# Four statistics slots for the gated outputs, later mixes and keys, and an earlier last gate in the closing stage of a four-layer kernel

## The chip, the cores and the metric

The kernel runs on one core of a Trainium2 chip. The core has five engines that work beside each other and meet at semaphores: TensorE (PE, matrix products and transposes, weight loads PEld), VectorE (DVE), ScalarE (ACT), GpSimd (POOL) and SyncE (SP, which issues DMAs). Each engine executes its own queue strictly in order. The metric is the device time of one execution in microseconds (us).

## The reference

The input x is (8, 512, 128): eight batches of 512 tokens with 128 channels. Four layers follow, each as x = x + layernorm(layer(layernorm(x))):

```
layer 1: full attention, 16 heads of 8
layer 2: mixture of experts, top 2 of 8, hidden 512, gelu
layer 3: causal attention with rope, 16 query heads, 4 key/value heads of 8
layer 4: x_prev = x shifted by one token (zero for the first)
         xr = mu_r * x + (1 - mu_r) * x_prev
         xk = mu_k * x + (1 - mu_k) * x_prev
         out = sigmoid(xr @ W_r.T) * (square(relu(xk @ W_k.T)) @ W_v.T)
```

The change touches layer 4 alone, and its place beside the last steps of layer 3.

## The kernel before

Everything is worked batch by batch: tiles hold 128 channels or tokens on the partitions and 512 elements in the free dimension (T = 512, as NT = 4 blocks of 128). Attention is a pipeline of steps: step b attends batch b (of 0 to 7), finishes batch b - 1 (output product, layernorm, residual) and computes, eight units ahead, the row maxima of the scores. A step has 16 units: four groups of four heads, and in each the four key tiles t = 0 to 3. Every engine walks through the same list of (step, unit); `run_steps` calls for each unit first `unit(b, u)`, the attention's share of that engine, and then `after(b, u)`, in which the work of other layers is hung in. Since a queue is in order, the place in this list is the only schedule: an instruction that waits holds up all behind it on its engine.

In unit (b, u) TensorE computes scores for the maxima of unit u + 8 (`score`, L591), transposed scores of unit u (`score_t`, L553) with the causal masks, the product of probabilities and values of the unit before (`values`, L536), and at most one "misc" item in the PSUM bank PM: a transpose or projection, by the table CAUSAL_MISC, and the shifts xs0 to xs6 of layer 4 by the table SHIFTS (xs1 at (6, 11), xs2 at (6, 15), xs3 at (7, 2), xs4 at (7, 7), xs5 at (7, 11), xs6 at (7, 13)). PM is one bank: the next item waits until the last was read. ScalarE takes the exponentials (L720) and copies most items out of PM (L668, L689, L694). VectorE takes the maxima (L785; score banks come in two pairs), reads item oT1 (L818, L823) and item "out" (L876) at the start of the next unit, and computes the layernorm statistics (L251, L260). The units with t = 2 and 3 are narrow, with one turn of scores and not two. In step 7 there is no batch 8, so scores for maxima end with unit 7.

Layer 4 for batch b goes: `input_stats` (VectorE), `input_rstd` and `input_normal` (GpSimd; for batches 6 and 7 `input_normal` is VectorE's), the transposes xs (TensorE, L519; L1585 for batch 7), the copy into one of two tiles XS (ScalarE, L689 or L1592), `difference` (GpSimd, L1606), `mix` (VectorE, L1612, two instructions of 128x512), `key` (TensorE, L1621), `key_relu` (ScalarE, L1628), `key_square` (GpSimd, L1632), `receptance` (TensorE, L1645), `gate_of` (ScalarE sigmoid, L1651), `value` (TensorE, L1660), `gated` (VectorE product, L1667), `output_stats` (VectorE), `output_rstd` (GpSimd, power L286 and product L1688), `output_normal` (ScalarE, L1694, four of 128x128), `output_add` (GpSimd, L1701), and the store of the batch (SyncE, L1980, in the order of the batches). For batch 7 `last_rstd` and `last_add` (VectorE, L291 and L1710) take the place of the last three.

Two things tie these together. The copy of xs of batch b waits for mix b - 2, since XS has two tiles. And the output statistics use two slots of `stat`, `mv`, `ve`, `rstd` and NM in turn, so that `output_stats` of batch b waits for `output_normal` of batch b - 2:

```
            slot = OUT_SLOT[b % 2]
            v.wait_ge(f_gated, b + 1)
            if b >= 2:
                v.wait_ge(f_ln2, b - 1)
```

Which unit carries which part is written out by hand in STATS_IN, DIFFERENCES and MIXES and in `mix_tensor`, `mix_scalar`, `mix_gpsimd` and `mix_vector`; the order behind the last unit stands in `end_tensor`, `end_scalar`, `end_gpsimd` and `end_vector`. There `unit(NB, u)` are the shares of the attention's last finish: on ScalarE unit 0 copies the last values (L701) and unit 3 the attention output XOT (L694); on TensorE unit 0 transposes it (item oT3), unit 3 is item xoT and unit 4 item "out"; on VectorE unit 1 reads oT3, unit 5 copies "out", and unit 9 is add_output (normalise Y, L291, and add it to x, L462); on GpSimd unit 7 is its power.

## Time and profile before

| what | us |
|---|---|
| median of three runs | 1077.12 (1075.23 to 1078.97) |
| the profiled execution | 1076.38 |
| its span | 1074.6 |
| PE busy | 902.7 (84%) |
| DVE busy | 851.9 (79%) |
| ACT busy | 690.3 (64%) |
| POOL busy | 606.7 (56%) |

The span is the time from the first to the last recorded event of the profiled execution; the shares are parts of it. A matmul's end is modelled and matmuls overlap, so a busy TensorE is not one at its peak. "Idle before" in a timeline names what the engine waited for longest. The granted clock of TensorE (PEclk) is 1.00 at 2.4 GHz and 0.50 at 1.2 GHz.

### The profile page before, as it was taken

The page shows a single profiled execution, that of the slowest core. Times are in us where ns is not written, and L with a number is a line of the kernel's source. Part 1 is how long each engine was busy: PE and PEld are TensorE (multiplying, and loading weights), DVE is VectorE, ACT ScalarE, POOL GpSimd, SP SyncE. Part 2 cuts the span into 40 slices and gives each one's busy share as a digit, 9 for nine tenths or more (in the row PEclk, how much of TensorE's full clock was granted, in tenths as well). Part 3 has the DMA queues.
Part 4 walks back from the last instruction along what each step waited for, and adds up shares of the span by engine and source line. Part 5 has one row for each costly group of instructions (what it writes and reads, how often), then busy time and mean ns, then how long its engine had stood idle before and what let it go on. Part 6 is the DMA issues. An engine that isn't in the chain of part 4 may idle for free.

```text
span 1074.6 us, 20245 instructions
## 1 busy us (share of the span) xinstructions
PE 902.7 (84%) x7105; PEld 436.3 (41%) x7105; DVE 851.9 (79%) x1772; ACT 690.3 (64%) x1330; POOL 606.7 (56%) x747
## 2 busy tenths in 40 slices
PE   1699999999999999824999987789899999979871
PEld 0122323232332322213888765344454454445361
DVE  5788888989989898243878988769989989787666
ACT  1278887878778777603777762456666666756644
POOL 1324263858676462553125475758778775675345
PEclk9999999999999999756999998679999999998986
DMA  7464462728272712403788774224124123120002
GB/s 207 96 194 139 148 162 115 203 108 237 93 222 100 211 58 102 145 20 102 233 247 262 229 234 115 75 44 103 45 60 103 44 61 83 40 46 3 2 10 69
DMA packets 86925, 128.11 MB, mean 119 GB/s; under 512 B 12324, under 2 KB 59684, under 8 KB 85796
## 3 DMA queue, kind: packets, MB, share of 16 engines
q1 hardware_dynamic: 82728, 118.42, 38.0%
q0 software_dynamic: 4096, 8.40, 2.7%
q8 instruction: 57, 0.93, 0.4%
q14 instruction: 44, 0.36, 0.1%
HBM read 64.13 MB, written 62.13 MB: 117 GB/s over the span
## 4 chain that ended last, share of the span: by engine, by line
PE 34%; DVE 11%; POOL 6%; issue 2%; ACT 1%; DMA 1%; SPq 0%; POOLq 0%; DVEq 0%; ACTq 0%
PE PV L536 5%; PE PS L591 5%; PE PS L1276 4%; PE PS L1278 3%; PE PS L1277 3%; DVE MX L785 3%; PE PS L553 2%; PE PM L478 2%; DVE YM L291 2%; PE PS L567 1%; DVE stat L251 1%; PE PV L1287 1%; DVE HL L1399 1%; PE PV L1317 1%; POOL XNS L291 1%
## 5 line engine op out<-in xcount | busy, mean ns | idle before, releaser
L785 DVE TENSOR_REDUCE MX<-PS 128x2 f32<-128x1024 f32 (+2 forms) x448 | 503.6, 1138 | 94.4 <-PE PS L591 44.1
L720 ACT ACTIVATE arena<-PS 128x512 f32<-128x512 f32 (+1 forms) x896 | 459.1, 565 | 153.0 <-PE PS L557 68.6
L591 PE MATMUL PS<-ops 48*128 48x512 bf16 (+3 forms) x1024 | 288.9, 360 | 50.7 <-DVE MX L785 32.0
L536 PE MATMUL PV<-arena,VO 128*32 128x512 f32 (+3 forms) x2048 | 243.8, 549 | 1.2 <-ACT arena L720 1.2
L557 PE MATMUL PS<-ops 50*128 50x512 bf16 x512 | 169.0, 387 | 12.2 <-ACT arena L720 11.3
L591 PEld LDWEIGHTS PS<-ops 48*128 48x128 bf16 x1024 | 71.8, 96 | 255.7 <-issue 158.1
L553 PE MATMUL PS<-ops 50*128 50x512 bf16 (+1 forms) x384 | 125.5, 370 | 3.7 <-ACT arena L720 2.4
L1399 DVE TENSOR_TENSOR HL<-H,HH 128x512 fp32r<-128x512 f32 x92 | 70.5, 766 | 21.0 <-ACT HH L1343 19.3
L272 POOL TENSOR_TENSOR ve<-mv,eps 128x4 f32<-128x4 f32 x47 | 13.7, 291 | 129.5 <-DVE mv L260 129.2
L1376 POOL TENSOR_TENSOR ZL<-ZF,ZH 128x512 fp32r<-128x512 f32 x23 | 30.2, 1313 | 86.1 <-ACT ZH L1357 82.4
L1152 POOL DMA_INDIRECT grouped_rows<-ZB,SLOT x64 | 63.3, 989 | 19.5 <-issue 18.0
L557 PEld LDWEIGHTS PS<-ops 50*128 50x128 bf16 x512 | 39.7, 93 | 73.1 <-ACT arena L720 59.0
L567 PE MATMUL PS<-W 64*128 64x128 bf16 x512 | 67.8, 225 | 0.0
L1339 ACT ACTIVATE H<-PS,PARAMS 128x512 f32<-128x512 f32 x92 | 60.9, 694 | 9.4 <-PE PS L1278 8.7
L536 PEld LDWEIGHTS PV<-arena,VO 128*32 128x32 f32 x2048 | 41.0, 109 | 48.9 <-issue 36.3
L444 POOL TENSOR_TENSOR SPL<-QS,zero 128x512 bf16<-128x512 f32 (+1 forms) x30 | 31.6, 1054 | 47.5 <-ACT QS L676 42.9
L609 PE MATMUL PS<-W 64*128 64x64 bf16 x512 | 55.8, 201 | 0.0
L1508 POOL DMA_INDIRECT YG<-grouped_rows,SLOT x48 | 46.3, 964 | 14.4 <-issue 13.0
L275 POOL TENSOR_TENSOR rstd<-ve,minus_half 128x4 f32<-128x4 f32 x47 | 49.1, 1044 | 3.7
L609 PEld LDWEIGHTS PS<-W 64*128 64x128 bf16 x512 | 44.9, 103 | 10.5 <-issue 3.7
L567 PEld LDWEIGHTS PS<-W 64*128 64x128 bf16 x512 | 45.1, 99 | 5.3 <-issue 1.0
L1108 POOL TENSOR_TENSOR GAP<-TOPS 128x4 f32<-128x4 f32 x8 | 1.6, 201 | 78.4 <-DVE SELS L1053 78.4
(192 smaller groups left out, 1718.9 us busy)
## 6 DMA issues: line engine op xcount, KB each, us to landing
WB<-expert_weights SPq DMA_DIRECT2D x46, 512.0 KB, 4.8
grouped_rows<-RT SPq DMA_DIRECT2D x80, 256.0 KB, 2.7
ops<-scratch_q SPq DMA_DIRECT2D x64, 192.0 KB, 5.0
expert_weights<-WST SPq DMA_DIRECT2D x8, 1024.0 KB, 7.3
scratch_q<-SPL SPq DMA_DIRECT2D x16, 384.0 KB, 2.6
ops<-scratch_k SPq DMA_DIRECT2D x32, 192.0 KB, 4.3
ZTK<-grouped_rows SPq DMA_DIRECT2D x23, 256.0 KB, 4.4
grouped_rows<-YOUT SPq DMA_DIRECT2D x23, 256.0 KB, 4.0
```

What stands on the lines that cost most here:

```text
L275: pool.tensor_tensor(rstd[:, slot, :], ve[:, slot, :], minus_half[:, :].to_broadcast([128, NT]), ALU.pow).then_inc(chain, 1)
L536: m = pe.matmul(PV[32 * j:32 * j + 32, q0(t):T], values_of(b, t, g, j), P[:, u % 4, j, q0(t):T], start=(t == 0 and g % 2 == 0), stop=(t == ...
L553: return pe.matmul(ONE_B[j][:, 0:2 * (last - first)], KO[r, b % 2, g, tile], QO[r, b % 2, g * HG // 2:(g + 1) * HG // 2, first:last], star ...
L557: return pe.matmul(ONE_B[j][:, :], KO[r, b % 2, keys_at(h), tile], QO[r, b % 2, h // 2, :], start=True, stop=True)
L567: return pe.matmul(dst[:, :, at:at + TILE_ROWS], CAUSAL[r, 1, piece, :], CAUSAL[r, 0, piece, at:at + TILE_ROWS].unsqueeze(1).to_broadcast( ...
L591: m = pe.matmul(bank[:, at:at + keys(i)], QO[r, b % 2, h // 2, i * 128:(i + 1) * 128], KO[r, b % 2, keys_at(h), 0:keys(i)], start=at == 0, ...
L609: return pe.matmul(bank[:, first:first + TILE_ROWS], CAUSAL[r, 2, piece, :], eye, start=False, stop=piece == 1)
L720: nc.scalar.activation(dst, src, ACT.Exp).then_inc(S["p_ready"], 1)
L785: nc.vector.tensor_reduce(mx, src, AX.X, ALU.max).then_inc(S["a_free"], 1)
L1152: pool.indirect_dma_start(RS, bass.IndirectOffsetOnAxis(ap=SLOT[:, n, k, i:i + 1], axis=0), ZB[:, n % 3, i, :], None).then_inc(r_scattered ...
L1339: nc.scalar.activation(H[:, k, :], hidden_bank(k), ACT.Gelu, bias=bias1(n, k)).then_inc(e_h, 1)
L1399: nc.vector.tensor_tensor(HL[:, n % 2, k, :], H[:, k, :], HH[:, n % 2, k, :].bitcast(F32), ALU.subtract).then_inc(e_hl, 1)
```

## The change

The statistics get seven slots and NM four, and the outputs of batches 0 to 6 use four of them in turn, so that `output_stats` waits for `output_normal` of batch b - 4. The mixes 0 to 4 move to later units: from (6, 10), (6, 13), (7, 1), (7, 4), (7, 9) to (6, 13), (6, 15), (7, 5), (7, 9), (7, 11); mix 5 moves from (7, 13) to (7, 14), mix 6 stays. Their differences stay where they were. Units 9 to 15 of step 7 carry the keys 0, 1, 2 in every second unit and not the keys 0 to 5, with their relus and squares one and two units behind; receptance 0 moves from unit 13 to 12, receptance 1 stays at 14. Keys 3 to 6 follow in the closing orders, which are rewritten on all four engines: on VectorE the gate product and the statistics of batch 7 stand ahead of the output statistics of batches 4 to 6, and `last_add` ahead of those of 5 and 6.

```diff
@@ -161,14 +161,14 @@
         R = sb("R", [128, RN])
         ident_b = sb("ident_b", [128, 128], BF16)
         rope_t = sb("rope_t", [128, NT, 2, D // 2])
-        stat = sb("stat", [128, 5, NT, 8])
-        mv = sb("mv", [128, 5, NT, 2])
-        ve = sb("ve", [128, 5, NT])
-        rstd = sb("rstd", [128, 5, NT])
+        stat = sb("stat", [128, 7, NT, 8])
+        mv = sb("mv", [128, 7, NT, 2])
+        ve = sb("ve", [128, 7, NT])
+        rstd = sb("rstd", [128, 7, NT])
         eps5 = sb("eps5", [128, 1])
         eps6 = sb("eps6", [128, 1])
         minus_half = sb("minus_half", [128, 1])
-        NM = sb("NM", [128, 2, 2, NT])
+        NM = sb("NM", [128, 2, 4, NT])
         QO = ops[:, 0:2 * PAIRS * T].rearrange("p (c h t) -> p c h t", c=2, h=PAIRS)
         KO = ops[:, 2 * PAIRS * T:].rearrange("p (c h t) -> p c h t", c=2, h=PAIRS)
         P = arena[:, :].rearrange("p (r h t) -> p r h t", r=4, h=HG)
@@ -1545,7 +1545,7 @@
         XS = at("XS", [128, 2, T + 2], w_at + 4 * (NB + 2) * T)
         OUT_BANKS = ONE_B + [PV]
         LAST = NB - 1
-        IN_SLOT, OUT_SLOT = (4, PRE), (AGAIN, ROUTE)
+        IN_SLOT, OUT_SLOT = (4, PRE), (AGAIN, ROUTE, 5, 6)
         f_const, f_stats, f_rstd, f_ln, f_ln_v, f_xs_ps, f_xs, f_diff, f_mix, f_k_ps, f_k, f_k2, f_k2_last = (
             sem(n) for n in ("f_const", "f_stats", "f_rstd", "f_ln", "f_ln_v", "f_xs_ps", "f_xs", "f_diff", "f_mix",
                              "f_k_ps", "f_k", "f_k2", "f_k2_last"))
@@ -1672,27 +1672,27 @@
                 stats_of(v, 4, lambda i: XNS[:, b, i, :], l_stats2, 0)
                 add_eps(v, 4, 2, l_stats2)
                 return
-            slot = OUT_SLOT[b % 2]
+            slot = OUT_SLOT[b % 4]
             v.wait_ge(f_gated, b + 1)
-            if b >= 2:
-                v.wait_ge(f_ln2, b - 1)
+            if b >= 4:
+                v.wait_ge(f_ln2, b - 3)
             stats_of(v, slot, lambda i: XNS[:, b, i, :], f_stats2, b * 3)
             v.wait_ge(f_stats2, b * 3 + 2)
-            nc.vector.tensor_scalar(NM[:, 0, b % 2, :], mv[:, slot, :, 0], -1.0, 0.0, ALU.mult, ALU.add)
+            nc.vector.tensor_scalar(NM[:, 0, b % 4, :], mv[:, slot, :, 0], -1.0, 0.0, ALU.mult, ALU.add)
             add_eps(v, slot, b * 3 + 2, f_stats2)
 
         def output_rstd(pool, b):
-            slot = OUT_SLOT[b % 2]
+            slot = OUT_SLOT[b % 4]
             power(pool, slot, (b + 1) * 3, f_stats2, f_rstd2)
             pool.wait_ge(f_rstd2, b * 2 + 1)
-            pool.tensor_tensor(NM[:, 1, b % 2, :], NM[:, 0, b % 2, :], rstd[:, slot, :], ALU.mult).then_inc(f_rstd2, 1)
+            pool.tensor_tensor(NM[:, 1, b % 4, :], NM[:, 0, b % 4, :], rstd[:, slot, :], ALU.mult).then_inc(f_rstd2, 1)
 
         def output_normal(act, b):
-            slot = OUT_SLOT[b % 2]
+            slot = OUT_SLOT[b % 4]
             act.wait_ge(f_rstd2, (b + 1) * 2)
             for i in range(NT):
                 ins = nc.scalar.activation(XNS[:, b, i, :], XNS[:, b, i, :], ACT.Identity,
-                                           bias=NM[:, 1, b % 2, i:i + 1], scale=rstd[:, slot, i:i + 1])
+                                           bias=NM[:, 1, b % 4, i:i + 1], scale=rstd[:, slot, i:i + 1])
             ins.then_inc(f_ln2, 1)
 
         def output_add(pool, b):
@@ -1713,17 +1713,17 @@
                     (LAST, 10): 6}
         DIFFERENCES = {(NB - 2, 9): 0, (NB - 2, 12): 1, (LAST, 0): 2, (LAST, 3): 3, (LAST, 8): 4, (LAST, 12): 5,
                        (LAST, 14): 6}
-        MIXES = {(NB - 2, 10): 0, (NB - 2, 13): 1, (LAST, 1): 2, (LAST, 4): 3, (LAST, 9): 4, (LAST, 13): 5, (LAST, 15): 6}
+        MIXES = {(NB - 2, 13): 0, (NB - 2, 15): 1, (LAST, 5): 2, (LAST, 9): 3, (LAST, 11): 4, (LAST, 14): 5, (LAST, 15): 6}
 
         def mix_tensor(pe, b, u):
-            if b == LAST and 9 <= u < 15:
-                key(pe, u - 9)
-            if b == LAST and u in (13, 14):
-                receptance(pe, u - 13)
+            if b == LAST and u in (9, 11, 13):
+                key(pe, (u - 9) // 2)
+            if b == LAST and u in (12, 14):
+                receptance(pe, (u - 12) // 2)
 
         def mix_scalar(act, b, u):
-            if b == LAST and 10 <= u < 16:
-                key_relu(act, u - 10)
+            if b == LAST and u in (10, 12, 14):
+                key_relu(act, (u - 10) // 2)
 
         def mix_gpsimd(pool, b, u):
             if (b, u) in DIFFERENCES:
@@ -1733,8 +1733,8 @@
                 input_rstd(pool, n)
                 if n < NB - 2:
                     input_normal(pool, n)
-            if b == LAST and 11 <= u < 16:
-                key_square(pool, u - 11)
+            if b == LAST and u in (11, 13, 15):
+                key_square(pool, (u - 11) // 2)
 
         def mix_vector(v, b, u):
             if (b, u) == (NB - 2, 0):
@@ -1747,38 +1747,44 @@
                 mix(v, MIXES[b, u])
 
         def end_tensor(pe, unit):
-            key(pe, 6)
+            key(pe, 3)
             unit(NB, 0)
             value(pe, 0)
             unit(NB, 3)
+            key(pe, 4)
+            unit(NB, 4)
             value(pe, 1)
-            unit(NB, 4)
             receptance(pe, 2)
+            key(pe, 5)
             value(pe, 2)
             receptance(pe, 3)
+            key(pe, 6)
             value(pe, 3)
+            last_shift_in(pe)
             receptance(pe, 4)
-            last_shift_in(pe)
             value(pe, 4)
             receptance(pe, 5)
+            value(pe, 5)
             receptance(pe, 6)
-            value(pe, 5)
             key(pe, 7)
             receptance(pe, 7)
             value(pe, 6)
             value(pe, 7)
 
         def end_scalar(act, unit):
-            key_relu(act, 6)
             unit(NB, 0)
             gate_of(act, 0)
+            key_relu(act, 3)
             gate_of(act, 1)
             unit(NB, 3)
+            key_relu(act, 4)
             gate_of(act, 2)
+            key_relu(act, 5)
             gate_of(act, 3)
+            key_relu(act, 6)
             output_normal(act, 0)
+            last_shift_out(act)
             gate_of(act, 4)
-            last_shift_out(act)
             gate_of(act, 5)
             gate_of(act, 6)
             key_relu(act, 7)
@@ -1788,24 +1794,26 @@
                 output_normal(act, b)
 
         def end_gpsimd(pool, unit):
+            key_square(pool, 3)
+            output_rstd(pool, 0)
+            key_square(pool, 4)
+            unit(NB, 7)
             key_square(pool, 5)
             key_square(pool, 6)
-            output_rstd(pool, 0)
-            unit(NB, 7)
+            input_rstd(pool, 7)
             output_add(pool, 0)
-            input_rstd(pool, 7)
             output_rstd(pool, 1)
             difference(pool, 7)
             output_rstd(pool, 2)
             output_add(pool, 1)
             output_rstd(pool, 3)
             output_add(pool, 2)
+            last_rstd(pool)
             output_rstd(pool, 4)
             output_add(pool, 3)
             output_rstd(pool, 5)
             output_add(pool, 4)
             output_rstd(pool, 6)
-            last_rstd(pool)
             output_add(pool, 5)
             output_add(pool, 6)
 
@@ -1822,16 +1830,18 @@
             gated(v, 3)
             input_normal(v, 7)
             output_stats(v, 1)
+            output_stats(v, 2)
+            mix(v, 7)
             gated(v, 4)
-            mix(v, 7)
+            output_stats(v, 3)
             gated(v, 5)
-            output_stats(v, 2)
             gated(v, 6)
-            for b in range(3, NB - 1):
-                output_stats(v, b)
             gated(v, 7)
             output_stats(v, 7)
+            output_stats(v, 4)
             last_add(v)
+            output_stats(v, 5)
+            output_stats(v, 6)
 
         FETCHES = {9: (0, 0), 10: (0, 1), 17: (1, 0), 18: (1, 1)}
```

## Rows read from the trace of the kernel before

**Rows 1.** The page, part 2: TensorE's granted clock, 40 slices, tenths of full speed.

```profile
PEclk9999999999999999756999998679999999998986
```

**Rows 2.** Timelines: start, duration in us, engine, line, operation [idle before, its releaser].

```profile
964.35 0.75 DVE L1612 SCALAR_TENSOR_TENSOR XNS<-XD,W,XS 128x512 f32<-128x512 f32 x1 [3.30 <-POOL XD L1606]
...
967.02 1.12 PE L519 MATMUL PM<-W,XNS 128*128 128x128 f32 x4 [4.73 <-DVE XO L823]
...
995.64 0.75 DVE L1612 SCALAR_TENSOR_TENSOR XNS<-XD,W,XS 128x512 f32<-128x512 f32 x1 [2.68 <-POOL XD L1606]
...
997.71 0.39 PE L488 MATMUL PM<-ident_b,MS 128*8 128x128 bf16 x4 [3.26 <-DVE Y L876]
```

**Rows 3.** Windows: stretch, busy us of each engine, then PEclk, DMA share, GB/s.

```profile
922.72:953.34 30.62, 29.25 (x366) 15.25 (x367) 26.10 (x61) 20.82 (x46) 17.89 (x22) 1.00 0.30 73
960.50:1003.35 42.85, 33.03 (x374) 17.54 (x371) 31.54 (x80) 22.26 (x47) 21.81 (x28) 0.84 0.01 2
953.34:958.95 5.61, 5.46 (x65) 2.78 (x65) 4.75 (x16) 4.90 (x12) 5.42 (x7) 1.00 0.02 3
968.07:975.38 7.31, 7.31 (x62) 3.08 (x61) 4.79 (x15) 4.36 (x9) 2.49 (x4) 0.53 0.01 2
998.58:1003.35 4.77, 4.77 (x48) 2.42 (x49) 4.10 (x15) 2.08 (x5) 1.23 (x2) 0.64 0.01 3
1041.69:1046.69 5.00, 5.00 (x24) 5.00 (x25) 3.22 (x14) 1.03 (x2) 2.20 (x3) 0.51 0.00 0
```

**Rows 4.** Timelines of VectorE and GpSimd: maxima, statistics, half a mix, GpSimd's normalisation.

```profile
969.47 1.23 DVE L785 TENSOR_REDUCE MX<-PS 128x2 f32<-128x1024 f32 x1 [2.50 <-PE PS L609]
...
972.39 0.87 DVE L251 BATCH_NORM_STATS2 stat<-X 128x6 f32<-128x128 f32 x4
...
973.59 0.92 DVE L785 TENSOR_REDUCE MX<-PS 128x2 f32<-128x768 f32 x1
...
976.08 0.86 DVE L1612 SCALAR_TENSOR_TENSOR XNS<-XD,W,XS 128x512 f32<-128x512 f32 x1
...
975.16 3.73 POOL L291 TENSOR_SCALAR XNS<-X,mv,rstd 128x128 f32<-128x128 f32 x4
```

**Rows 5.** Timeline of TensorE in step 7: the two passes of one key.

```profile
1020.15 1.02 PE L1621 MATMUL PS<-XNS,W 128*128 128x512 f32 x2
```

**Rows 6.** Timelines of the closing part, from the last values to the output normals.

```profile
1027.12 0.42 PE L536 MATMUL PV<-arena,VO 128*32 128x128 f32 x8
...
1031.45 1.11 PE L525 MATMUL PM<-W,XOT 128*128 128x128 f32 x8
...
1036.02 1.11 DVE L291 TENSOR_SCALAR Y<-Y,mv,rstd 128x128 f32<-128x128 f32 x4 [0.23 <-POOL rstd L275]
...
1039.47 1.02 POOL L286 TENSOR_TENSOR rstd<-ve,minus_half 128x4 f32<-128x4 f32 x1 [0.49 <-DVE ve L281]
...
1040.52 1.11 DVE L291 TENSOR_SCALAR XNS<-X,mv,rstd 128x128 f32<-128x128 f32 x4 [0.53 <-POOL rstd L286]
...
1041.69 1.12 PE L1585 MATMUL PS<-W,XNS 128*128 128x128 f32 x4 [4.66 <-DVE XNS L291]
...
1049.83 1.95 PE L1660 MATMUL PS<-W,KS 128*128 128x128 f32 x16
...
1050.78 3.17 ACT L1694 ACTIVATE XNS<-XNS,NM,rstd 128x128 f32<-128x128 f32 x8
```

**Rows 7.** Timelines of the last 20 us, and the page's group of output DMAs.

```profile
1055.41 1.26 POOL L1701 TENSOR_TENSOR X<-X,XNS 128x512 f32<-128x512 f32 x1
...
1061.98 0.68 DVE L1667 TENSOR_TENSOR XNS<-PS,XMR 128x512 f32<-128x512 f32 x1
...
1065.32 3.01 DVE L291 TENSOR_SCALAR XNS<-XNS,mv,rstd 128x128 f32<-128x128 f32 x4 [1.12 <-POOL rstd L286]
1068.36 0.69 DVE L1710 TENSOR_TENSOR X<-X,XNS 128x512 f32<-128x512 f32 x1
...
out_dram<-X SPq DMA_DIRECT2D x8, 256.0 KB, 2.3
```

## The prediction

> **What bounds the kernel now.** I read the page first. Its clock line shows TensorE below full clock in three of the last four slices (26.9 us each) [rows 1], where steps 6 and 7 and the end lie, which the change touches; so I read the chain of waits there, then the timeline of each engine around the places where the chain leaves TensorE, then sums over windows. A unit is written (step, unit).
>
> Two places stand out [rows 2]. VectorE waits 3.30 us at 964.35 for GpSimd's difference before mix 0 of (6, 10); behind mix 0 in its queue stand the reciprocal and product that read oT1, and TensorE, which needs that PSUM bank, sits idle 4.73 us until 967.02. The same at (7, 4): VectorE waits 2.68 us for difference 3, the copy of "out" stands behind it, and TensorE is idle 3.26 us until 997.71, and 0.48 us more between the end of those four (998.10) and the next scores (998.58). Each time its clock then falls to half (1.2 instead of 2.4 GHz): 968.07 to 975.38 takes 7.31 us at 0.53, where 953.34 to 958.95, the same two kinds of units and one transposition (0.59 us) more, took 5.61 at full clock [rows 3]. That makes 7.31 - 5.02 = 2.3 us, and 0.45 us for the transposition at 967.02 (1.12 us): 2.75 lost. 998.58 to 1003.35 ran at 0.64; at full clock its 4.77 us would be about 3.3: 1.45 lost. The stretch from oT1 of step 6 to the end of (7, 7) took 42.85 us; the same units one step earlier, with more work on TensorE, took 30.62 [rows 3].
>
> The end is another chain: batch 7's statistics, shift, key, value. VectorE's last gate starts at 1061.98 though TensorE's last value product was done ten us before, because four output statistics stand ahead of it and each waits for one of two slots [rows 7].
>
> **Mixes later (gain 10.3).** Mix 0 goes to (6, 13), 1 to (6, 15), 2 to (7, 5), 3 to (7, 9), 4 to (7, 11). The differences stay where they are, three units or more ahead, so those waits go. oT1 is then read behind its transposes: reciprocal, maximum and product end at about 962.5, TensorE resumes there: 967.02 - 962.55 = 4.5 gained. With 2.75, 3.26 + 0.48 and 1.45 this is 12.4, the end from above.
> What is late next is VectorE itself. In (6, 12) to (6, 15) it now has maxima of 2 x 1.15, 2 x 0.9, 1.15 and 0.6, splits 0.15, two statistics of 1.2 (972.39 to 973.59) and both mixes of 1.45: 11.3 us [rows 4], against 8.35 us of TensorE at full clock (5.0 as above; 1.55 for (6, 14), as 958.95 to oT1 at 960.50; 1.2 for (6, 15), as 961.1 to 962.29, where the idle time began [rows 2, 3], and 0.6 for its transposition). It ends (6, 15) at about 975.3. The two pairs of score banks cover part: walking turn by turn (a score waits for the maximum two turns before), TensorE waits about 0.35 at (6, 14), 0.5 at (7, 0), 1.4 at (7, 1). I take 2.1 to 2.3 off and get 10.3; (7, 8) starts at 993.0 instead of 1003.35, 32.5 us after oT1, still above the 30.62 of the step before. The end from below: the backlog makes one idle stretch as long as that of 997.71, with its clock: 10.3 - 3.3 - 1.5 = 5.5. Mix 2 at (7, 5) has no maximum behind it that a score waits for; the shift evictions of ScalarE that wait for mixes 0, 2 and 3 (at (6, 15), (7, 7), (7, 11)) come 1.0, 1.0 and 3.3 us after them in the walk, so they cost nothing, with the first two as the thin places.
> GpSimd's input normalisation of batch 3 now runs beside mix 0. The trace has such a pair: 0.86 us for the half mix at 976.08 instead of 0.75, beside GpSimd's four tensor_scalars of 3.73 us [rows 4]: 0.1, inside the rounding.
> The Trainium skill, page "SBUF — State Buffer", section "Who interferes with whom", speaks against this: VectorE instructions with two SBUF inputs, or in a two-port mode, and GpSimd shut each other out for a whole instruction, and the one that issues first wins. By the page each half mix could lose up to one of the four GpSimd instructions (3.73 / 4 = 0.9 us), 2 to 3 us for mixes 0 and 1 together, and the sum would be 1069.5. I stay with the row.
>
> **Keys behind the last exponential (gain 2.8).** Units 9 to 15 of step 7 carried keys 0 to 5 and now carry 0 to 2. A key is 1.02 us for its two passes, and the next begins before its end: 0.93 each [rows 5], three of them 2.8. ScalarE's exponentials still end before the next scores in these units. Key 3 takes the place of key 6 ahead of the last values. So these values, which ended at 1027.12 + 0.42 = 1027.54 [rows 6], end at 1014.4. Bounds: 0 (exponentials bind in their place) to 3.1.
>
> **The end, in the clock of before (add -13.1 to every time; loss 2.9).** ScalarE drains the last values at once (0.1 gained), but has relu 3 between its two gates, 0.5: XOT is late by 0.4 and "out" starts at 1031.8 instead of 1031.6 (TensorE's row at 1031.45, whose first matmul waited [rows 6]). Then value 1, receptance 2, key 5, value 2: 0.9 each (two such blocks took 1.95 at 1049.83 [rows 6]), so value 2 ends at 1036.5, and gate product 2, which stands ahead of add_output on VectorE, ends at 1037.2. The normalisation of Y, ready at 1036.3, starts then instead of at 1036.02 [rows 6], 0.2 more beside square 5: batch 7's residual and statistics are late by 1.35, GpSimd's power starts at 1040.8 instead of 1039.47.
> output_add(0) now follows that power at once on GpSimd, beside input_normal(7) on VectorE. The one place where they meet in the trace is 1065.32: four tensor_scalars took 3.01 us beside two additions, where those at 1040.52 took 1.11 [rows 6, 7]. One addition: +1.0, so XNS is ready at 1043.95 instead of 1041.65, 2.3 late. Bounds: 0 and 1.3.
> The page named above leaves this open, since by it the first to issue wins: if VectorE is first, GpSimd waits, nothing is lost, and the sum is 1.0 lower.
> TensorE has then been idle 4.7 us, as before (4.66 [rows 6]), and again runs at half clock for about 5 us (the last of [rows 3]). Behind the shift stand nine blocks and not eight (receptance 4 moved behind it): key 7 ends at 1052.35 (before 1049.12), value 7 at 1055.2 (1051.78). ScalarE's output normals begin at 1054.1 instead of 1050.78, 3.3 late.
> GpSimd is in order, and its output_add(1) waits for normal 1, 1055.7. Behind it stand six additions of 1.26, four pairs of power and product (1.02 + 0.2), and last_rstd 1.02 [rows 7]: 7.6 + 5.0 + 1.0 = 13.6, so 1069.3 with nothing waiting. VectorE does gate 7 at 1055.1 and last_add from 1060.6 to 1062.4, and only then statistics 5 (to 1064.0), for which output_rstd(5) waits 0.3 to 0.6; normal 6 (1.65, against 1.26 of the addition beside it) costs 0.4; one addition waits 0.5 for VectorE's. output_add(6) ends at 1070.8. Before, the last instruction ended at 1069.05 [rows 7]: 1.75 late. So the end moves from VectorE to GpSimd: the four slots free VectorE of seven us and GpSimd uses them up. Batches 6 and 7 now leave together at the end, and not 1.3 us apart (two transfers of 256 KB, 2.3 us each from issue to landing [rows 7]): between 0 and 2.3 more, 1.1 taken. Together 2.9. Bounds of the end: 1 gained (no collision, full clock sooner) to 6 lost (below).
>
> **Sum.** 10.3 + 2.8 - 2.9 = 10.2 us. The profiled execution took 1076.38 us (span 1074.6 and 1.8 around it), 0.74 below the median 1077.12. After: profiled 1066.2, median 1066.9.
>
> **Rivals.**
> A: VectorE's backlog gives TensorE one more long idle stretch at (7, 0) or (7, 1), with half clock behind it. For it: 11.3 against 8.35 us, and differences and shifts that share GpSimd with input normalisations of 3.1 to 3.7 us. Against: each wait in the walk is at most 1.4 us, under half of the stretches that brought a fall. 1066.9 + 4.8 = 1071.7. Chance 0.16.
> B: the end is no longer than before: VectorE wins the port and ScalarE's normals pace GpSimd better than I walk. For it: GpSimd is idle in much of 1040 to 1052 and could take square and addition there. Against: in the order as written output_add(1) blocks it. 1066.9 - 2.9 = 1064.0. Chance 0.14.
> C (other side): half clock becomes the rule, from the point where TensorE idles over 3 us once in each four units of (6, 13) to (7, 7). At the 7.31 : 5.02 of rows 3 these 28.3 us of work become 41, the gain of the first part shrinks from 10.3 to 1.7, and if the queue behind the shift stays at half clock to value 7 (six blocks of 0.9 more, 5.4), the sum is 1.7 + 2.8 - 2.9 - 5.4 = 3.8 slower: 1080.9. Against: both idle stretches had one cause, which goes. Chance 0.05.
> D: the change doesn't do what it says: the sooner gate is true (1055.1 for 1061.98), but ends nothing; if besides the keys' gap is filled by exponentials, 2.8 goes: 1069.7. Chance 0.1.
> Forecast: 0.55.
>
> **Numbers.** Range 1061 (12.4 + 2.8 + 1 gained is 16.2) to 1073 (A and a part of D's loss). 0.3% is 3.2 us, about what a measurement of this kernel tells from no change. Faster 0.91, same 0.04, slower 0.05.
>
> **What would show it.** Right: no VectorE wait for XD over 0.5 us between 960 and 1000 and clock 1.0 there; (7, 8) about 32.5 us after oT1; three keys between exponentials; input_normal(7) stretched to about 2 us beside an addition; gate 7 six us or more ahead of the last instruction, which is GpSimd's. Wrong: a new fall of the clock in steps 6 or 7; VectorE last; the last values less than 10 us earlier.

## The result, and the profile after

The changed kernel takes 1067.96 us (median, 1062.58 to 1073.38) where the kernel before takes 1077.0 beside it (1073.46 to 1083.26): a ratio of 0.992, with a 95% interval of 0.990 to 0.994. Run once more, later, beside the kernel before it took 1063.70 for 1077.75, a ratio of 0.990 (0.986 to 0.993). The prediction was 1066.9 us, range 1061 to 1073. The profiled execution has a span of 1064.8 us, 9.8 less than before. The medians are 9.0 us apart in the first comparison and 14.1 in the second.

To see where the 9.8 us come from, the path is cut at four places that TensorE's and the last engine's rows give in every trace: the start of item oT1 of step 6 (A), the first scores of (7, 8) (B), the end of the last values (C), the end of the last instruction (D), and the end of the span (E).

| kernel | A | A to B | B to C | C to D | D to E |
|---|---|---|---|---|---|
| before | 960.50 | 42.85 | 24.19 | 41.51 | 5.55 |
| after | 961.03 | 32.08 | 21.77 | 43.08 | 6.84 |
| difference | +0.53 | -10.77 | -2.42 | +1.57 | +1.29 |

Nothing was changed ahead of A, so its +0.53 is chance: in the twelve traces of this case A lies between 955.00 and 962.08.

The page's clock line after, for [rows 1]:

```profile
PEclk9999999999999999855999999579999998999986
```

Of the last four slices, 8986 before, the first has risen from 8 to 9 (it lies between A and B); the last two, which hold the end, are 86 as they were. The line is coarse, and the 8 at the 34th slice lies ahead of everything that the change touches. The windows settle it: the stretch from A to B, which [rows 3] show at 0.84 (columns as there).

```profile
961.03:993.11 32.08, 28.88 (x374) 15.71 (x371) 28.65 (x68) 21.61 (x47) 21.34 (x26) 1.00 0.01 3
```

The same 374 matmuls, full clock throughout. TensorE is now busy 28.88 of 32.08 us and VectorE 28.65: no long stall is left, and TensorE's longest waits are short ones for VectorE. Timelines of the same stretch, for [rows 2] and [rows 4]; the first four rows are TensorE's four longest waits there, then come mix 0 on VectorE and what GpSimd does beside mixes 0 and 1.

```profile
963.42 0.66 PE L519 MATMUL PM<-W,XNS 128*128 128x128 f32 x4 [0.61 <-DVE XO L823]
969.62 0.28 PE L591 MATMUL PS<-ops 48*128 48x256 bf16 x1 [0.55 <-DVE MX L785]
...
977.30 0.33 PE L591 MATMUL PS<-ops 48*128 48x384 bf16 x1 [1.07 <-DVE MX L785]
980.05 0.39 PE L488 MATMUL PM<-ident_b,MS 128*8 128x128 bf16 x4 [0.59 <-DVE XO L823]
...
970.35 0.85 DVE L1612 SCALAR_TENSOR_TENSOR XNS<-XD,W,XS 128x512 f32<-128x512 f32 x1
971.13 0.75 DVE L1612 SCALAR_TENSOR_TENSOR XMR<-XD,W,XS 128x512 f32<-128x512 f32 x1
...
970.22 3.71 POOL L291 TENSOR_SCALAR XNS<-X,mv,rstd 128x128 f32<-128x128 f32 x4
974.89 0.61 POOL L272 TENSOR_TENSOR ve<-mv,eps 128x4 f32<-128x4 f32 x1 [0.96 <-DVE mv L260]
975.58 1.42 POOL L275 TENSOR_TENSOR rstd<-ve,minus_half 128x4 f32<-128x4 f32 x1
```

No mix between A and B waits for a difference any more, and TensorE's waits of 4.73 and 3.26 us are replaced by waits of at most 1.07. (Behind B one mix still does: mix 6 waits 3.97 us for its difference, at 1011.17, and TensorE doesn't stand for it.)

Timelines of the closing part, for [rows 6] and [rows 7].

```profile
1018.97 1.16 PE L525 MATMUL PM<-W,XOT 128*128 128x128 f32 x8 [0.17 <-ACT XOT L694]
...
1024.38 1.11 DVE L291 TENSOR_SCALAR Y<-Y,mv,rstd 128x128 f32<-128x128 f32 x4
...
1028.80 1.26 POOL L1701 TENSOR_TENSOR X<-X,XNS 128x512 f32<-128x512 f32 x1
1028.86 2.04 DVE L291 TENSOR_SCALAR XNS<-X,mv,rstd 128x128 f32<-128x128 f32 x4 [0.52 <-POOL rstd L286]
1030.96 1.12 PE L1585 MATMUL PS<-W,XNS 128*128 128x128 f32 x4 [4.66 <-DVE XNS L291]
1041.32 3.17 ACT L1694 ACTIVATE XNS<-XNS,NM,rstd 128x128 f32<-128x128 f32 x8
1042.42 0.69 DVE L1667 TENSOR_TENSOR XNS<-PS,XMR 128x512 f32<-128x512 f32 x1 [0.20 <-PE PS L1660]
1043.03 1.27 POOL L1701 TENSOR_TENSOR X<-X,XNS 128x512 f32<-128x512 f32 x1 [6.76 <-ACT XNS L1694]
...
1048.93 0.69 DVE L1710 TENSOR_TENSOR X<-X,XNS 128x512 f32<-128x512 f32 x1
1048.96 1.79 POOL L1701 TENSOR_TENSOR X<-X,XNS 128x512 f32<-128x512 f32 x1
...
1056.70 1.26 POOL L1701 TENSOR_TENSOR X<-X,XNS 128x512 f32<-128x512 f32 x1 [0.55 <-ACT XNS L1694]
```

Measured from the last values (C), batch 7's gate product is at +27.54 and was at +34.44: seven us sooner. It ends nothing. GpSimd stands 6.76 us at output_add(1) for normal 1, works its queue off behind it, and is last at 1057.96. The chain of waits says nearly the same: two of its pieces (start, us, engine, line), the first addition behind the wait and the last but one of all. Between them it leaves GpSimd once, from `last_rstd` through VectorE's `last_add` to statistics 5, for which GpSimd waits 0.43 us. Before, the chain ended on VectorE, in the 3.01 us of [rows 7] and `last_add`.

```profile
1043.03 1.27 POOL X L1701
...
1054.94 1.21 POOL X L1701
```

### The profile page after: what moved, and what is told of

The parts are those of the page before. It is cut to its first block, busy times and chain, and to the rows that moved or that the text cites. A ratio compares the mean times of both kernels' runs of the same rounds, so it can differ in the third digit from the quotient of the medians.

```text
span 1064.8 us, 20243 instructions
## 1 busy us (share of the span) xinstructions
PE 897.9 (84%) x7105; PEld 433.2 (41%) x7105; DVE 849.9 (80%) x1772; ACT 689.6 (65%) x1330; POOL 607.2 (57%) x747
## 4 chain that ended last, share of the span: by engine, by line
PE 35%; DVE 10%; POOL 4%; issue 2%; ACT 1%; DMA 1%; POOLq 0%; SPq 0%; ACTq 0%; DVEq 0%
PE PV L536 6%; PE PS L591 6%; PE PS L1276 4%; PE PS L1278 4%; PE PS L1277 3%; DVE MX L785 3%; PE PS L553 2%; PE PM L478 2%; DVE YM L291 2%; PE PS L567 1%; PE PV L1287 1%; DVE HL L1399 1%; PE PV L1317 1%; PE PM L488 1%; PE PM L525 1%
## 5 line engine op out<-in xcount | busy, mean ns | idle before, releaser
L553 PE MATMUL PS<-ops 50*128 50x512 bf16 (+1 forms) x384 | 123.1, 365 | 3.9 <-ACT arena L720 2.4
L272 POOL TENSOR_TENSOR ve<-mv,eps 128x4 f32<-128x4 f32 x47 | 14.1, 300 | 125.8 <-DVE mv L260 125.4
```

What stands on the lines that cost most here:

```text
L553: return pe.matmul(ONE_B[j][:, 0:2 * (last - first)], KO[r, b % 2, g, tile], QO[r, b % 2, g * HG // 2:(g + 1) * HG // 2, first:last], star ...
```

## Experiments

The kernel before ran beside each group: 1079.21 us with mixes_only, old_mixes, slots_only and no_collision, 1080.63 with fill_gap, early_normal, mix1_late and combined, 1077.75 with the last two. Ratios are to it. Each label is followed by its edit, or by the main part of it. The times alone don't tell the edits of the end from each other: the changed kernel itself has 1067.96 and 1063.70. What such an edit is worth is read from its trace, piece by piece, at the same clock.

**mixes_only**: the kernel before with only the mixes 0 to 4 at their new units; mix 5 stays at (7, 13). Its edit is shown. **old_mixes**: the changed kernel with the first of these two lines in place of its own table, so that mix 5 too is back at (7, 13).

```diff
-        MIXES = {(NB - 2, 10): 0, (NB - 2, 13): 1, (LAST, 1): 2, (LAST, 4): 3, (LAST, 9): 4, (LAST, 13): 5, (LAST, 15): 6}
+        MIXES = {(NB - 2, 13): 0, (NB - 2, 15): 1, (LAST, 5): 2, (LAST, 9): 3, (LAST, 11): 4, (LAST, 13): 5, (LAST, 15): 6}
```

> The kernel before with mixes 0 to 4 alone at their new units; keys, slots and closing orders as before. Theory M (two stalls of VectorE behind the mixes, with the half clock behind them, are the whole gain of the change; later keys and longer end cancel): VectorE never waits over 0.5 us for a difference between 960 and 1003, clock 1.00 there, (7, 8) starts 32.2 us after oT1 of step 6 and not 42.85, the end (last values to last instruction) stays 41.5 us; time 10.5 us under before, ratio 0.990. Rival K (keys behind the last exponential carry a third of it): then this run gains 7 us or less. Rival B (VectorE's backlog needs the freed units 9 to 15): a new idle stretch over 3 us, gain 5.5.

> The changed kernel with the mixes back at their old units. Theory M: both stalls return (4.7 and 3.3 us idle on TensorE, half clock behind each), units 9 to 15 are 2.4 us shorter than before, the end 2.9 us longer, so the time is that of before, ratio 1.000 (0.998 to 1.002). Rival K: ratio 0.993, as far as keys and slots carry a gain of their own.

mixes_only: 1064.55 us, ratio 0.987 (0.981 to 0.993). old_mixes: 1079.31 us, ratio 1.000 (0.997 to 1.004). One table carries the whole gain: with it alone the kernel is no slower than with the whole change, as far as the intervals tell, and without it the rest of the change brings nothing. From A to B mixes_only took the 32.08 us of after; old_mixes took 43.37, with both stalls back. Timeline of TensorE in old_mixes, its two long waits:

```profile
967.66 1.11 PE L519 MATMUL PM<-W,XNS 128*128 128x128 f32 x4 [4.73 <-DVE XO L823]
...
998.34 0.59 PE L488 MATMUL PM<-ident_b,MS 128*8 128x128 bf16 x4 [3.26 <-DVE Y L876]
```

mixes_only has another end than after: from C to D 41.56 us against 43.08, from D to E 5.52 against 6.84. So keys and the new end do 2.43 of good (B to C, 24.20 against 21.77) and 1.52 + 1.32 = 2.84 of harm. The 1.52 moves with the clock: from C to D the changed kernel's second profile has 42.87, mix1_late 42.72 and old_mixes 41.81, with the same closing orders.

**slots_only**: the changed kernel with the old mixes and the old places of the keys, in the units and in the closing orders; left of the change are the four slots, the order of batch 7's gate, statistics and last_add on VectorE, and last_rstd ahead of output_rstd(4) on GpSimd. Two places of its edit:

```diff
-            if b == LAST and u in (9, 11, 13):
-                key(pe, (u - 9) // 2)
+            if b == LAST and 9 <= u < 15:
+                key(pe, u - 9)
...
-            key(pe, 3)
+            key(pe, 6)
```

> The kernel before with four slots, the gate product and statistics of batch 7 ahead of output statistics 4 to 6 and last_add ahead of 5 and 6 on VectorE, last_rstd ahead of output_rstd(4) on GpSimd; mixes, keys and all else as before. Theory G (GpSimd's queue of six additions, powers and last_rstd sets the end once VectorE does not): gate product 7 moves from 1061.98 to about 1053.2 on the clock of before, yet the last instruction ends only 1.7 us sooner, on GpSimd, and the last two stores leave together, 1.1 us later against it: time 0.5 us under before (from 2 under to 0.5 over), ratio 0.9995. Rival V (VectorE's statistics alone held the end): the end is 6 to 8 us sooner, ratio 0.994.

1077.65 us, ratio 0.999 (0.996 to 1.002). The gate product of batch 7 starts 26.72 us after C, 7.7 sooner than before, and C to D is 40.97 instead of 41.51: 0.5 us for 7.7, and the stores take more than that back (6.87 instead of 5.55 from D to E). That excludes rival V. The 0.5 is short of the 1.7 expected, partly by clock: the half clock behind the shift lasted 5.9 us here, and 4.9 before (1041.69 to 1046.59), so that the output normals began 0.5 us later after C. Window behind the shift in slots_only:

```profile
1043.31:1049.25 5.94, 5.94 (x28) 5.94 (x29) 3.45 (x14) 1.19 (x2) 2.20 (x3) 0.50 0.00 0
```

At the same clock the end would have come about 1.0 us sooner (an estimate, 0.54 + 0.50).

The keys' worth comes from two pairs with the same clock in each (receptance 0 moves with the keys; in the first pair mix 5 moves too, by one unit). Windows from B to C: mixes_only (six keys) and after (three), then slots_only (six) and old_mixes (three).

```profile
992.12:1016.32 24.20, 22.62 (x175) 9.62 (x174) 15.68 (x39) 17.11 (x36) 11.91 (x13) 1.00 0.01 2
```

```profile
993.11:1014.88 21.77, 20.11 (x169) 8.59 (x168) 14.13 (x39) 15.33 (x32) 8.80 (x10) 1.00 0.01 2
```

```profile
1002.16:1029.16 27.00, 25.42 (x175) 10.15 (x174) 10.47 (x26) 17.11 (x36) 10.61 (x11) 0.87 0.01 2
```

```profile
1004.51:1029.06 24.55, 22.89 (x169) 9.11 (x168) 9.01 (x26) 15.33 (x32) 8.01 (x8) 0.86 0.01 2
```

Six matmuls fewer, and 2.43 and 2.45 us less. These four windows show something else: before had full clock from B to C (24.19 us), slots_only with the same matmuls 0.87 (27.00). In slots_only the clock rose to 0.82 behind the second stall (1000 to 1004) and fell again, to 0.61 and 0.54 in the next two windows of 4 us; old_mixes did much the same (0.90 in 1003 to 1007, 0.51 in 1007 to 1014). So what follows a stall can cost 3 us more than the one trace of before showed. From A to C after took 53.85 us, and old_mixes, which differs in the mixes alone, 67.92: the table is worth 14.1 us between these two, where between before and mixes_only it is 10.8.

**no_collision**: output_add(0) moved behind difference 7, away from VectorE's input_normal(7).

```diff
             input_rstd(pool, 7)
-            output_add(pool, 0)
             output_rstd(pool, 1)
             difference(pool, 7)
+            output_add(pool, 0)
             output_rstd(pool, 2)
```

> The changed kernel with GpSimd's output_add(0) moved behind difference(7). Theory P (an addition of GpSimd beside input_normal(7) of VectorE costs that one 0.93 us): input_normal(7) takes 1.11 us and not 2.04, the shift's transposes start 0.9 us sooner against the last values, and the chain up to the output normals and the last instruction follow: 0.9 us under the changed kernel. Rival Q (the stretch was not the addition's doing): 2.0 us again, no difference. A difference this small is read from the trace, not from the time.

1063.44 us, ratio 0.987 (0.981 to 0.994). Timelines of VectorE and TensorE in no_collision, and windows behind the shift:

```profile
1025.17 1.12 DVE L291 TENSOR_SCALAR XNS<-X,mv,rstd 128x128 f32<-128x128 f32 x4 [0.52 <-POOL rstd L286]
...
1026.34 1.11 PE L1585 MATMUL PS<-W,XNS 128*128 128x128 f32 x4 [3.73 <-DVE XNS L291]
...
1026.34:1029.30 2.96, 2.96 (x14) 2.96 (x15) 2.73 (x22) 0.70 (x2) 1.38 (x3) 0.50 0.00 0
1029.30:1032.00 2.70, 2.70 (x26) 2.70 (x25) 1.84 (x2) 1.09 (x2) 2.70 (x3) 0.99 0.03 6
```

The normalisation takes 1.12 us again and not 2.04, the shift comes 0.92 sooner, and C to D is 40.89, 2.19 less than after. The source view of L291 says where the 0.92 was: in after the first of the four instructions took 1.28 us, until the addition's end, and the other three 0.33 each; here all four took 0.34. The 1.3 us beyond the collision itself is clock: half clock lasted 3 us here, where after has

```profile
1030.96:1036.80 5.84, 5.83 (x28) 5.84 (x29) 4.75 (x26) 1.19 (x2) 3.64 (x5) 0.51 0.16 45
```

The shorter wait need not be what shortened the half clock. old_mixes has the end of after and the same wait of 4.66, but half clock ended 3.0 us behind the shift and not 5.7, and its C to D was 41.81 against 43.08. Timeline of TensorE and windows in old_mixes:

```profile
1045.15 1.11 PE L1585 MATMUL PS<-W,XNS 128*128 128x128 f32 x4 [4.66 <-DVE XNS L291]
...
1045.15:1048.15 3.00, 3.00 (x14) 3.00 (x15) 2.73 (x22) 0.74 (x2) 1.43 (x3) 0.50 0.31 87
1048.15:1052.00 3.85, 3.85 (x34) 3.61 (x33) 2.98 (x11) 1.33 (x3) 2.22 (x3) 1.00 0.00 0
```

So of the 2.19 us, 0.92 belong to the edit for certain, and up to 1.3 to the length of the half clock, which varies by itself. Against old_mixes, whose half clock was as short, C to D is 0.92 less.

**fill_gap**: the last shift placed behind receptance 6, so that five more blocks of TensorE cover its wait; ScalarE's copy of it moves behind gate 5.

```diff
             value(pe, 3)
-            last_shift_in(pe)
             receptance(pe, 4)
...
             receptance(pe, 6)
+            last_shift_in(pe)
             key(pe, 7)
```

> The changed kernel with receptances 4, 5, 6 and values 4, 5 moved ahead of the last shift's transposes on TensorE, and gates 4 and 5 ahead of its copy on ScalarE; GpSimd and VectorE as changed. Theory H (the 4.7 us of idle TensorE ahead of the shift, with the half clock behind it and the nine blocks queued there, delay key 7): TensorE idles at most 0.7 us ahead of the shift, its clock stays at 1.00, key 7 waits for the mix and not for the queue, the output normals start 3.0 us sooner after the last values, and the last instruction ends 3 us sooner (40.1 us after the last values and not 43.1). Rival W (GpSimd's and VectorE's own queues hold the end anyway): the normals start sooner and the end stays.

1063.74 us, ratio 0.987 (0.981 to 0.994); C to D 41.13, 1.95 less than after. The timeline of TensorE in fill_gap shows why not 3.0:

```profile
1026.77 0.66 PE L1585 MATMUL PS<-W,XNS 128*128 128x128 f32 x4 [0.20 <-DVE XNS L291]
1031.40 1.14 PE L1621 MATMUL PS<-XNS,W 128*128 128x512 f32 x2 [3.98 <-DVE XNS L1612]
```

The idle time did not go, it moved from ahead of the shift to ahead of key 7, which waits for the mix, and values 6 and 7 then ran at a lowered clock (2.79 us for the pair that took 1.95). The output normals began 2.3 us sooner after C and not 3.0, and GpSimd still waited 4.42 us for normal 1. How much of the 1.95 is the edit's is open too: against old_mixes, which had the short half clock without it, C to D is only 0.68 less.

**early_normal**: output_normal(1) on ScalarE between gates 4 and 5, so that GpSimd's output_add(1) does not stand until the last gate.

```diff
             gate_of(act, 4)
+            output_normal(act, 1)
             gate_of(act, 5)
...
-            for b in range(1, LAST):
+            for b in range(2, LAST):
```

> The changed kernel with one line moved: output_normal(1) of ScalarE stands behind gate 4 and not behind gate 7. Theory G2 (GpSimd, blocked 6.8 us at output_add(1), is what ends the kernel): GpSimd's idle stretch shrinks to about 1 us and output_add(1) and output_rstd(3) are done in it; they cost 2.5 us behind gate 7 before, so the last instruction ends 2.5 us sooner (40.6 us after the last values). Rival W2 (the start of output_normal(2) behind gate 7 paces the end): 0.5 us or nothing.

1064.04 us, ratio 0.987 (0.981 to 0.993); C to D 41.23, 1.85 less. Timeline of GpSimd in early_normal:

```profile
1032.27 1.27 POOL L1701 TENSOR_TENSOR X<-X,XNS 128x512 f32<-128x512 f32 x1
...
1038.98 1.26 POOL L1701 TENSOR_TENSOR X<-X,XNS 128x512 f32<-128x512 f32 x1 [3.28 <-ACT XNS L1694]
```

The wait of 6.76 us for normal 1 becomes one of 3.28 for normal 2. The half clock was as long as in after (5.5 us behind the shift) and gate 7 came no sooner (+27.46 after C), so the 1.85 are the edit's. So the queue of GpSimd behind that wait is what ends the kernel. It is 1.85 and not the 2.5 expected: GpSimd's queue now waits three times for VectorE's statistics (0.43, 0.45 and 0.28 us), where after had one such wait (0.43).

**mix1_late**: mix 1 at (7, 1) instead of (6, 15), to thin out VectorE in the narrow units of step 6.

```diff
-        MIXES = {(NB - 2, 13): 0, (NB - 2, 15): 1, (LAST, 5): 2, ...
+        MIXES = {(NB - 2, 13): 0, (LAST, 1): 1, (LAST, 5): 2, ...
```

> The changed kernel with mix 1 at (7, 1) and not at (6, 15). Theory L (VectorE's backlog of both mixes and two statistics in (6, 12) to (6, 15) makes TensorE wait, 1.85 us over (7, 0) and (7, 1)): those waits go, and (7, 8) starts 30.8 us after oT1 of step 6 and not 32.1. Rival: the wait moves with the mix to (7, 2), 32.0 us again; or the copy of xs3, which waits for mix 1, comes late and costs more, 33 us.

1066.83 us, ratio 0.988 (0.981 to 0.994). A to B is 31.00 us, 1.08 less, as expected (30.8), but B to C 23.25, 1.48 more than after, at a clock of 0.93. Whether the edit did that is open: the changed kernel itself did the same in its second profile. Windows of after_again and mix1_late, each 2 us behind its own (7, 8):

```profile
990.00:995.00 5.00, 4.41 (x22) 1.52 (x22) 4.63 (x11) 3.30 (x8) 1.30 (x2) 0.67 0.01 3
```

```profile
995.00:1000.00 5.00, 4.41 (x22) 1.39 (x22) 4.54 (x11) 3.16 (x8) 1.40 (x2) 0.66 0.01 3
```

**combined**: the last three ideas of the end together (the shift behind receptance 6, normal 1 early, output_add(0) behind output_rstd(2)), and besides statistics 4 between gates 5 and 6, last_rstd later and last_add behind all statistics.

```diff
-            last_shift_in(pe)
...
             receptance(pe, 6)
+            last_shift_in(pe)
...
             gate_of(act, 6)
+            output_normal(act, 1)
...
-            output_add(pool, 0)
...
             output_rstd(pool, 2)
+            output_add(pool, 0)
...
             gated(v, 5)
+            output_stats(v, 4)
...
-            output_stats(v, 4)
-            last_add(v)
             output_stats(v, 5)
             output_stats(v, 6)
+            last_add(v)
```

> Closing orders rewritten on four engines from the findings: the order of fill_gap on TensorE; ScalarE with gates 4 and 5 ahead of the shift's copy and output_normal(1) ahead of relu 7; GpSimd with the difference of batch 7 ahead of output_add(0) and the powers of 1 to 4 as early as their statistics; VectorE with output statistics 4 ahead of gate 6 and last_add as its last. Expected by theories P, H and G2 together: last instruction about 37.5 us after the last values (43.1 in the changed kernel), 5.5 us under the changed kernel, ratio to the kernel before 0.983. Rival W: the three overlap and two of them bring nothing: 40 us.

1059.45 us, ratio 0.983 (0.977 to 0.989); C to D 37.12 us, 5.96 less than after (expected 37.5). The three edits alone had saved 2.19, 1.95 and 1.85, 5.99 in all, though two of them act on the same idle stretch. But no half clock came behind the shift or key 7 here (behind a wait of 3.45 us before key 7, 1031.06 to 1036.00 had a granted clock of 1.00). What that adds, and what the other reorderings add, was not separated.

**best** and **after_again** (the changed kernel once more, beside it). best keeps the late shift and goes at GpSimd's queue in another way: the power of each batch stands ahead of the addition of two batches before, so that the addition finds its normal ready, and batch 6's addition goes to VectorE, behind last_add. Its main edits:

```diff
             input_rstd(pool, 7)
-            output_add(pool, 0)
-            output_rstd(pool, 1)
             difference(pool, 7)
+            output_rstd(pool, 1)
             output_rstd(pool, 2)
-            output_add(pool, 1)
+            output_add(pool, 0)
             output_rstd(pool, 3)
-            output_add(pool, 2)
-            last_rstd(pool)
+            output_add(pool, 1)
...
             last_add(v)
+            v.wait_ge(f_x, LAST - 1)
+            v.wait_ge(f_ln2, LAST)
+            x6 = X[:, (LAST - 1) * T:LAST * T]
+            nc.vector.tensor_tensor(x6, x6, flat(LAST - 1), ALU.add).then_inc(f_x, 1)
```

> The closing orders once more, built on combined: on GpSimd the difference of batch 7 stands ahead of output_rstd(1), powers run ahead of the additions, and VectorE adds batch 6 itself, behind last_add; VectorE's statistics of 5 and 6 stand ahead of those of 7; all output normals of ScalarE stand behind gate 7 again. If GpSimd's queue with its idle stretches is what ends the kernel (theory G2), the last instruction comes 34 us after the last values (37.1 in combined, 43.1 in the changed kernel), and the time is 9 us under the changed kernel, ratio to the kernel before 0.982 to 0.979. If ScalarE's six normals behind gate 7 bind instead: 36.5 us.

> The changed kernel unaltered, beside the others on the same chip. Ratio to the kernel before 0.991 by its first measurement; from oT1 of step 6 to (7, 8) 32.1 us, from there to the last values 21.8, from these to the last instruction 41 to 43.1, as the half clock behind the shift lasts.

best: 1058.94 us, ratio 0.984 (0.981 to 0.987), 4.8 us under the changed kernel's 1063.70 beside it. C to D is 37.35 us, no shorter than combined, and D to E 4.94 instead of 6.85. The 34 us and the 9 us expected were missed. Timelines of GpSimd, VectorE and TensorE in best say what binds now:

```profile
1029.64 2.07 PE L1621 MATMUL PS<-XNS,W 128*128 128x512 f32 x2 [2.59 <-DVE XNS L1612]
...
1035.28 1.27 POOL L1701 TENSOR_TENSOR X<-X,XNS 128x512 f32<-128x512 f32 x1 [1.04 <-ACT XNS L1694]
...
1042.69 1.01 POOL L286 TENSOR_TENSOR rstd<-ve,minus_half 128x4 f32<-128x4 f32 x1
1043.66 2.48 POOL L1701 TENSOR_TENSOR X<-X,XNS 128x512 f32<-128x512 f32 x2
...
1043.73 3.01 DVE L291 TENSOR_SCALAR XNS<-XNS,mv,rstd 128x128 f32<-128x128 f32 x4 [2.22 <-POOL rstd L286]
```

From difference 7 on GpSimd waits 0.18 and 1.04 us and no more, and ScalarE's last two normals wait for its powers (0.49 and 0.82 us), so the rival of the expectation, ScalarE's six normals, isn't what binds, though its 36.5 us is nearer. `last_rstd` comes late in GpSimd's full queue, VectorE waits 2.22 us for it, and batch 7's normalisation again falls beside two additions and takes 3.01 us, as in [rows 7]. `last_rstd` is the next thing to move; it wasn't tried. The rest of what the expectation missed was not taken apart.

The changed kernel's second profile has A to B 32.99 and B to C 23.29 us, where its first has 32.08 and 21.77: 2.4 us by clock, with the same instructions and no longer waits. Five other traces with these mixes and keys (no_collision, fill_gap, early_normal, combined, best) have the 53.85 us of after from A to C.

## Why the prediction was right, step by step

**Mixes: predicted 10.3, measured 10.77.** (7, 8) starts 32.08 us after oT1 and not 32.5. The waits foreseen were 0.35 at (6, 14), 0.5 at (7, 0) and 1.4 at (7, 1); they are 0.55, 0.19 and 1.07, and 0.59 more before the next item, which waits for oT1's product. The walk had the right sum, not the right places. TensorE resumed 2.39 us after A and not 2.05. The price of the half clock was that of one trace of before: in slots_only and old_mixes the same stalls cost 0.52 us more from A to B, and up to 2.8 more from B to C, so that 10.77 is at the low end of what the table is worth. The one thing not in the walk: GpSimd's addition of eps and power beside mix 1 (0.61 and 1.42 us, rows above, for 0.20 and 1.03 elsewhere), which ended nothing. mixes_only and old_mixes show that this part is the table's alone, from both sides.

**Mix 0 beside GpSimd's normalisation: predicted 0.1.** The first half took 0.85 and the second 0.75 us, beside tensor_scalars of 3.71 (3.14 at 960.69, with no mix beside them): 0.1 for VectorE, as predicted. The Trainium skill's page "SBUF — State Buffer", section "Who interferes with whom", by which each half could wait for one GpSimd instruction (0.9 us), would have put the sum at 1069.5. For this pair of instructions the trace doesn't agree, and the measurement decides. For others it does: where a mix meets a square or a difference of GpSimd, its first half takes 1.51 us, which the prediction didn't look at and which ended nothing here. Timelines of GpSimd and VectorE in before:

```profile
1015.51 1.04 POOL L1632 TENSOR_TENSOR KS<-QS 128x512 f32<-128x512 f32 x1
1015.59 1.51 DVE L1612 SCALAR_TENSOR_TENSOR XNS<-XD,W,XS 128x512 f32<-128x512 f32 x1 [1.88 <-POOL XD L1606]
```

**Keys: predicted 2.8, measured 2.42.** This term was mis-sized. It took three keys at 0.93 each; the two clean pairs give 2.43 and 2.45, 0.81 each. TensorE's busy time fell by 2.51 (22.62 to 20.11) and its idle time rose by 0.08 (1.58 to 1.66). So the gaps were not filled by exponentials, which was the lower bound's case; a key is worth 0.84 us of busy time in this stretch, where 0.93 was taken, a figure that no row shows as it is ([rows 5] have 1.02 for the two passes).

**The end: predicted 1.75 to the last instruction, measured 1.57.** In its order, in us later than before, counted from C: the transposes with "out" (L525) start 0.18 late (4.09 for 3.91), predicted 0.2; Y's normalisation starts 1.02 late (9.50 for 8.48) and ends as late, where the walk had 1.35, since square 5 was nearly done (1023.52 to 1024.56) and didn't stretch it (1.11 us); the collision gave 0.93 (2.04 for 1.11, the addition first by 0.06 us), predicted 1.0; the shift is 1.93 late, predicted 2.3; TensorE's wait 4.66, predicted 4.7; normals 3.20 late, predicted 3.3; the last instruction GpSimd's, as predicted. The chain was right, but that normals came out within 0.1 is in part luck: the shift was 0.37 less late than predicted, and the half clock behind it lasted 5.7 us and not the 4.9 of before, which cost about 0.4 (10.36 us from the shift to the normals for 9.09, where one block more is 0.9).

The prediction called 1065.32 the one place of before where GpSimd's addition meets VectorE. Its trace has more, and they point both ways: at 1055.46 VectorE's small instruction (0.16 elsewhere) stands behind the addition that began at 1055.41, and at 1037.49 it is the addition (1.26 elsewhere) that stands behind VectorE's, which began at 1037.17. So a bound of nothing lost was right to give. Timelines of before:

```profile
1055.46 1.24 DVE L281 TENSOR_SCALAR ve<-mv 128x4 f32<-128x4 f32 x1
...
1037.49 1.50 POOL L1701 TENSOR_TENSOR X<-X,XNS 128x512 f32<-128x512 f32 x1 [1.50 <-ACT XNS L1694]
```

**Stores: predicted 1.1, measured 1.29.** It was set between 0 and 2.3 without a row that decides it. slots_only and every other kernel with GpSimd's addition last has 6.83 to 6.91 us from D to E, mixes_only 5.52; so it belongs to this order of the end. Which part of it is the two transfers side by side was not separated.

**The sum.** 0.53 us of the 9.8 were lost ahead of the change. 10.77 + 2.42 - 1.57 - 1.29 - 0.53 = 9.8; predicted 10.2. The mechanism holds piece by piece. That the median came within 1.1 us of the forecast is partly luck: the same kernel's second median is 4.3 us lower, single executions in the first comparison lie between 1062.58 and 1073.38, and A alone moves by 7 us between traces.

**The rivals.** A (a new long idle stretch by VectorE's backlog) did not come: no wait over 1.07 us. But its harm can come without its cause: in the second profile of the changed kernel the clock fell twice between (6, 13) and (7, 9), behind waits of 1.07 us and less. B (an end no longer) fell: GpSimd's addition started first, by 0.06 us (1028.80 and 1028.86), and VectorE waited, as old rows had it; and normals did not pace GpSimd better. C fell: the clock was 1.00 from A to B in after, and 0.95 in its second profile. D said that the sooner gate ends nothing, and slots_only shows just that, 0.5 us for 7.7; the prediction had counted this within its own forecast.

What the prediction did not ask: whether the edits are worth having together. By its own terms 2.8 and -2.9 cancel, and the mixes alone bring 10.3; mixes_only measures it.

## What to carry to other kernels

Of an in-order queue ask what stands behind the waiting instruction: two mixes that waited 3.30 and 2.68 us cost 11 us and more, since reads that release a PSUM bank stood behind them, and a table of units moved them off without touching anything else. Bringing the last input sooner is worth nothing where another engine's queue ends the kernel; find the first long wait in that queue (here GpSimd's 6.76 us for one normal) and reorder what lies behind it. Cut the path at a few instructions that every trace has and compare piece by piece at the same clock: A to B is 32.08 us in after, mixes_only and no_collision alike, where executions of one kernel differ by 10 us. And look how long a lowered clock lasted in both traces before you give a difference to an edit.

## What the runs showed of the hardware that was not expected

- The clock falls without a long idle stretch. In mix1_late it was 0.66 in 995 to 1000, where TensorE had had no wait over 0.61 us since A; in the second profile of the changed kernel to 0.66 and 0.67, behind waits of at most 1.07. Two profiles of one kernel differ by 2.4 us in 54 with it.
- How long half clock lasts behind the same wait of 4.66 us differs: 5.7 us in after, 3.0 in old_mixes, with the same instructions behind it.
- Where VectorE and GpSimd meet, the one that started first kept its time in most pairs here, and the other stood until it was done. GpSimd's addition of 128x512 first, by 0.06 us: it keeps 1.26 us, and the first of VectorE's four tensor_scalars takes 1.28 for 0.33. VectorE's `last_add` first, by 0.03 us (1048.93 and 1048.96): it keeps 0.69, and the addition takes 1.79. GpSimd's square first: half a mix takes 1.51 for 0.75.
- Small instructions are held as well: beside mix 1, whose halves kept 0.72 and 0.75 us, GpSimd's 128x4 addition of eps took 0.61 us for 0.20, and its power 1.42 for 1.03.
- One pair didn't do this: beside GpSimd's tensor_scalars of 128x128, which started first (970.22), half a mix took 0.85 us, and the four took 3.71 for 3.14. Why this pair differs is open.
